# A curvature layer's channel boundary: x into other buffers, and the mixes and the strip's edges in another order

**Profiler page.** The page is one execution under the profiler, slowest core; times in us unless marked ns, Lnnn a source line. Parts: engine busy times, 40 slices in busy tenths (PEclk is TensorE's granted clock), DMA queues, the critical chain, the costliest instruction groups (busy, mean ns, idle before and its releaser), DMA issues. The chain is left out here.

```text
span 37302.3 us, 503229 instructions
## 1 busy us (share of the span) xinstructions
PE 33074.8 (89%) x184242; PEld 24703.3 (66%) x184242; DVE 27860.4 (75%) x21612; ACT 26203.0 (70%) x21895; POOL 3862.8 (10%) x3524
## 2 busy tenths in 40 slices
PE   8999999999988888888888888888888888888888
PEld 5666666556676766767676676766767676676765
DVE  5666666662588888888888888888888888888844
ACT  5555555554287877878787787877878787787842
POOL 0000000000011111111111111111111111111100
PEclk9999999999999999999999999999999999999999
DMA  1111111115866666666666666666666666666668
GB/s 20 20 20 20 20 20 21 20 18 180 249 118 121 118 122 123 118 122 117 123 117 124 123 117 123 117 122 124 118 121 118 121 118 123 123 117 123 117 191 258
DMA packets 1105290, 4012.31 MB, mean 108 GB/s; under 512 B 99648, under 2 KB 597952, under 8 KB 763840
## 3 DMA queue, kind: packets, MB, share of 16 engines
q0 software_dynamic: 706560, 2849.55, 40.0%
q1 hardware_dynamic: 359200, 877.37, 9.1%
q10 hardware_dynamic: 38272, 269.24, 2.5%
HBM read 719.58 MB, written 405.28 MB: 30 GB/s over the span
## 5 line engine op out<-in xcount | busy, mean ns | idle before, releaser
L1041 PE MATMUL l_ps<-l_hi,l_mats 128*128 128x510 f32 x46240 | 13195.8, 400 | 3556.2 <-ACT l_d_uyy L1070 2110.2
L1041 PE MATMUL l_ps<-l_lo,l_mats 128*128 128x510 f32 x46240 | 13065.6, 397 | 0.0
L1041 PEld LDWEIGHTS l_ps<-l_hi,l_mats 128*128 128x128 f32 x46240 | 8804.6, 192 | 5827.3 <-ACT l_d_uyy L1070 2230.0
L1041 PEld LDWEIGHTS l_ps<-l_lo,l_mats 128*128 128x128 f32 x46240 | 8820.3, 191 | 2047.2
L500 DVE TENSOR_REDUCE l_top<-l_ps 128x8 f32<-128x512 f32 x2048 | 1407.9, 687 | 2695.8 <-PE l_ps L240 2695.3
L1252 DVE SCALAR_TENSOR_TENSOR l_d_uxx<-l_d_uxx,l_scl,l_d_uy 128x2040 f32<-128x2040 f32 (+1 forms) x800 | 1618.0, 2022 | 1876.2 <-DMA l_d_uxx<-l_uxy 1757.5
L1092 ACT ACTIVATE l_d_uy<-l_g,l_cst 128x2040 f32<-128x2040 f32 (+1 forms) x800 | 1396.5, 1746 | 2282.2 <-DVE l_g L1208 2282.2
L358 ACT ACTIVATE l_pt<-l_ps 128x512 f32<-128x512 f32 x2048 | 1220.4, 596 | 1831.8 <-PE l_ps L253 1828.6
L269 PE MATMUL l_ps<-l_pt,l_vz 128*32 128x64 f32 x32768 | 2196.6, 220 | 0.0
L240 PE MATMUL l_ps<-l_kz,l_qz 128*64 128x256 f32 x16384 | 2195.2, 390 | 0.0
L1178 POOL DMA_DIRECT2D l_u<-l_d_uxx x800 | 966.2, 1208 | 11114.4 <-DVE l_d_uxx L812 10017.9
(11 more groups left out here) (169 smaller groups left out, 52294.6 us busy)
## 6 DMA issues: line engine op xcount, KB each, us to landing
l_uy<-l_ux POOLq DMA_DIRECT2D x640, 1024.0 KB, 7.5
l_d_uxx<-l_uxy POOLq DMA_DIRECT2D x640, 1024.0 KB, 10.0
l_d_ux<-l_uy POOLq DMA_DIRECT2D x640, 1024.0 KB, 9.4
l_u<-l_d_uxx POOLq DMA_DIRECT2D x640, 1020.0 KB, 8.0
l1a_in<-planes SPq DMA_DIRECT2D x85, 1028.0 KB, 4.8
l1b_in<-planes SPq DMA_DIRECT2D x85, 1028.0 KB, 10.5
l3a_in<-planes SPq DMA_DIRECT2D x85, 1028.0 KB, 4.8
l3b_in<-planes SPq DMA_DIRECT2D x85, 1028.0 KB, 11.0
```

The source lines that it names most:

```text
L1041: mm = nc.tensor.matmul(psum[:, banks(k, o).start + j, 0:NW], mats[:, int(k == STRIP_KIND), index[vert, f / div], :], part[b][:, j, 2 + x: ...
```

**Timings so far.**

| | before |
|---|---|
| time, median of 3 | 37307.34 us |
| the profiled execution: its time / its span | 37304.08 us / 37302.3 us |
| TensorE busy / VectorE busy / ScalarE busy | 33074.8 us (89%) / 27860.4 us (75%) / 26203.0 us (70%) |
| curvature matmuls, first to last start | 10136.2 to 35606.8 us |
| accumulating DMAs (queue q0) | 2849.55 MB, 40.0% of the 16 DMA engines' span |
| other loads and stores (queue q1) | 877.37 MB, 9.1% of the 16 DMA engines' span |

**Reference program.**

```python
def step(u, _):
    ux, uy, uxx, uxy, uyy = _derivs(u)        # Sobel stencils, each clipped to +-10
    g2 = ux * ux + uy * uy
    denK = jnp.maximum(1.0 + g2, EPS)
    K = jnp.clip((uxx * uyy - uxy * uxy) / (denK * denK + EPS), -5.0, 5.0)
    denH = jnp.sqrt(1.0 + g2 + EPS)
    H = ((1.0 + uy * uy) * uxx - 2.0 * ux * uy * uxy + (1.0 + ux * ux) * uyy) / (2.0 * denH ** 3 + EPS)
    H = jnp.clip(H, -5.0, 5.0)
    diff = jnp.clip(alpha * K + beta * H, -1.0, 1.0)
    u = u + DT * diff
    u = jnp.pad(u[:, :, 1:-1, 1:-1], ((0, 0), (0, 0), (1, 1), (1, 1)), mode='edge')
    return (u, None)
u, _ = jax.lax.scan(step, x, None, length=10)
return 0.7 * u + 0.3 * x
```

**Modification.** x of chunks 0 and 1 is loaded into the uxy and uyy buffers of chunk 2 (before: its ux and uxx), x of chunks 2 and 3 into those of chunk 3; SyncE waits for VectorE's operation "k" of that chunk (before: its edges, which follow a whole chunk later). The mixes of chunks 0 and 1 stand at the end of chunk 2, that of chunk 2 at the end of chunk 3, ahead of the low part of the next channel's chunk 0; that of chunk 3 stays in the middle of the strip. The low part of the next channel's chunk 1 comes right behind the strip's sum. Then follow the clips of the next channel's chunk 0, the strip's edges, that chunk's gradient operations, and the strip's mix.

```diff
@@ -931,7 +931,7 @@
 
 
 
-    X_AT = {0: ("ux", 2), 1: ("uxx", 2), 2: ("ux", 3), 3: ("uxx", 3)}
+    X_AT = {0: ("uxy", 2), 1: ("uyy", 2), 2: ("uxy", 3), 3: ("uyy", 3)}
     x_buffer = [der[slot[user]][name] for name, user in X_AT.values()] + [x_strip]
 
     block = es.enter_context(nc.Block())
@@ -992,7 +992,7 @@
             load(x_strip, STRIP_KIND, g, x_in[STRIP_KIND], inside)
             for ks in ((0, 1), (2, 3)):
                 for k in ks:
-                    sp.wait_ge(edged, edges_at(g, (STEPS - 1) * KINDS + X_AT[k][1]))
+                    sp.wait_ge(dve_done, dve_at("k", g, (STEPS - 1) * KINDS + X_AT[k][1]))
                     load(x_buffer[k], k, g, x_in[k], inside)
                 for k in ks:
                     a = 0 if k == 0 else HALO
@@ -1245,8 +1245,9 @@
             low("clips")
             if not last:
                 clip_derivs(g, s1, k1, ["uy", "uyy"])
-            for k0 in mixes:
-                mix(g, k0)
+            if k == STRIP_KIND:
+                for k0 in mixes:
+                    mix(g, k0)
             dve.wait_ge(det, added_at(g, c))
             dve.wait_ge(act_done, act_at("inv_k", g, c))
             nc.vector.scalar_tensor_tensor(out=uxx, in0=uxx, scalar=scl[:, 6:7], in1=uy,
@@ -1267,8 +1268,8 @@
             add_and_clip(nc, uxx, uxx, ux, -0.01, 0.01).then_inc(dve_done, 1)
             if not last:
                 gradient(g, c + 1, k1)
-            else:
-                edges(g, c, k)
+                for k0 in mixes:
+                    mix(g, k0)
             if more and k >= STRIP_KIND - 1:
                 split_lo(g + 1, 0, k - (STRIP_KIND - 1))
 
@@ -1308,21 +1309,25 @@
             split_lo(0, 0, k)
 
         def channel(g, more):
-            clip_derivs(g, 0, 0, CLIPS)
-            gradient(g, 0, 0)
             for k in range(KINDS):
                 chunk(g, 0, k, first=k == 0)
             with dve.Fori(1, STEPS - 1) as s:
                 for k in range(KINDS):
                     chunk(g, s, k)
-            for k in range(3):
+            for k in range(2):
                 chunk(g, STEPS - 1, k, last_step=True)
-            chunk(g, STEPS - 1, 3, last_step=True, more=more, mixes=(0, 1))
-            chunk(g, STEPS - 1, STRIP_KIND, last=True, last_step=True, mixes=(2, 3))
+            chunk(g, STEPS - 1, 2, last_step=True, mixes=(0, 1))
+            chunk(g, STEPS - 1, 3, last_step=True, more=more, mixes=(2,))
+            chunk(g, STEPS - 1, STRIP_KIND, last=True, last_step=True, more=more, mixes=(3,))
+            if more:
+                clip_derivs(g + 1, 0, 0, CLIPS)
+            edges(g, (STEPS - 1) * KINDS + STRIP_KIND, STRIP_KIND)
+            if more:
+                gradient(g + 1, 0, 0)
             mix(g, STRIP_KIND)
-            if more:
-                split_lo(g + 1, 0, 1)
-
+
+        clip_derivs(0, 0, 0, CLIPS)
+        gradient(0, 0, 0)
         if CHANNELS > 1:
             with dve.Fori(0, CHANNELS - 1) as g:
                 channel(g, True)
```

**Predicted.** A chain of waits at the boundary between channels was taken to bound the kernel. Some 24 us at each of 15 boundaries, 360 us, plus some 15 us at the last channel's end gave 36930 us (36740 to 37110, 8 in 10).

**Outcome.** The edit hardly moved the run time (-0.49%).

| | before | after |
|---|---|---|
| time, median | 37309.8 us (6 runs, 37303.26 to 37320.78) | 37130.36 us (6 runs, 37115.7 to 37138.0) |
| ratio to before, 95% interval | | 0.9951 [0.9938, 0.9964] |
| the profiled execution: its time / its span | 37304.08 / 37302.3 us | 37138.0 / 37136.2 us |
| channel period (chunk 0's first operation to that of the next channel), mean of 15 | 1597.13 us | 1585.69 us |
| of it: last step's chunk 0 to the next channel's chunk 0 | 215.05 us | 206.80 us |

A forecast was written before the change was run, and what follows sets the result against it.

The forecast's parts named there:

- x of chunks 0 and 1 can leave at 13244.7, both are mixed near 13268: Channel boundary: x leaves at 13244.7, when "k" of chunk 2 ends; both chunks expected mixed near 13268.
- u lands near 13288: Channel boundary: the next channel's u, loaded after mix and store, expected landed near 13288; before, only at 13308.5.
- TensorE starts near 13307, 8 us earlier: Channel boundary: with the low part behind chunk 2's mix, TensorE starts near 13307, 8 us earlier than 13315.5.
- From TensorE's start to chunk 0: 36.3 us of copies, then 6 us more: Next channel's beginning: 36.3 us to the last copy's end, about 6 us for last clip and gradient; chunk 0 near 13350.
- The strip's two waits are hidden behind the copies: VectorE near the channel's end: waits of 11.44 us (strip's update) and 12.43 us (bottom row) become hidden.
- the 23.9 us: VectorE, ahead of the next channel's clips: the strip's waits for its update (11.44 us) and bottom row (12.43 us) together.
- Chunk 1's low part is worth a few us: Next channel's beginning: chunk 1's low part is ready earlier too, worth a few us.
- 15 us at the last channel's end: End of the last channel: some 15 us gained there, beside the 15 boundaries' 360 us.
- The strongest way to the other side: Rival at the boundary: low part 30 us later than thought, 8 us more per boundary, 37430 us; slower given 0.05.

**Why the prediction was right in direction and too large.**

The forecast was 36930 us (36740 to 37110); measured were 37130.36 us, 179 us less than before where some 375 were forecast.

**The main cause of the measured gain** is the strip's place on VectorE. Before, two waits at the channel's end, 11.4 us for the strip's update and 12.4 us for its bottom row, stood ahead of the next channel's clips and of its chunk 1's low part. The clips began at 13362.28, 10.6 us after ScalarE's last copy had ended, and TensorE stood still for chunk 1's low part for 13.5 us, besides its gap of 70 us at the boundary. After, the last clip begins as the last copy ends, and the 13.5 us are gone. With the strip's order (and chunk 1's low part) changed alone, the kernel took 37166.67 us (ratio 0.9964) and the channel period fell from 1597.1 to 1588.4 us, while TensorE's gap stayed at 69.7 us. With only the loads and mixes of x moved, it took 37223.99 us (period 1591.4 us): the bottom row is then issued earlier (104.5 instead of 107.9 us after the last matmul), and its wait fell from 12.4 to 3.6 us. The two halves work on the same waits and do not add up. Of the full change's 11.4 us per channel, 8.3 lie at the boundary and 3.8 in the next channel's first step, less some tenths elsewhere.

**The main cause of the shortfall** is that TensorE's start at the boundary, forecast 8 us earlier, did not move: the gap was 69.7 us before and 69.4 after. What came last was the accumulating DMA that VectorE's operation "k" of chunk 3 waits for; the low part that TensorE needs stands behind that "k". It landed 13.4 us later than before (48.8 against 35.4 us after the last matmul), in two parts of about the same size. It was issued 6.7 us later, since the mixes of chunks 0 and 1 now stand ahead of chunk 3 on VectorE; no run took this part away. And it took 21.8 us to land instead of 15.1, because of the shape of the stores. A DMA lands in shares, 16 for a load of 128 rows. A store of 124 rows has four landings in the trace, and the DMAs behind it, accumulating ones too, have the last four of their 16 shares late. With these stores cut into 112 and 12 rows, the changed kernel took 36976.91 us instead of 37130.36, the accumulation landed in 15.2 us, and TensorE's gap fell to 60.8 us. The rest of the shortfall is some 6 us per boundary between TensorE's start and the next channel's chunk 0, and 15 us at the last channel's end.

Point by point:

- *x of chunks 0 and 1 can leave at 13244.7, both are mixed near 13268.* Right: they left at 13244.6 and 13245.2, and both mixes were done at 13265.
- *u lands near 13288.* Nearly: 13293. But its first twelve shares were there at 13272; the last four, behind chunk 1's store with its four landings, came 21 us later.
- *TensorE starts near 13307, 8 us earlier.* This step failed: it started where it had. The forecast saw the low part behind the mix of chunk 2 and let x of chunk 2 set the time. That x was there in time. The forecast put the accumulation for chunk 3's "k", which stands further ahead on VectorE, at nothing: it was issued 6.7 us later and took 22 us to land instead of 15, and "k" waited 19.05 us for it. With the low part moved ahead of that "k", the gap fell to 52.5 us, but the channel only by 4.8 us, as the strip's own accumulations were late too, again with their last four shares (86.9 us against 78.3 for the twelfth).
- *From TensorE's start to chunk 0: 36.3 us of copies, then 6 us more.* The copies were right (36.5 us). The 6 us for the last clip and the gradient were mis-sized; behind the last copy the trace has 14.3: an idle 2.5 us of ScalarE, 3.7 us for its squares of ux and uy, which the gradient needs and the sum left out, 4.4 for the gradient, 1.1 for the strip's mix, 2.4 idle on VectorE. From TensorE's start to chunk 0 it was 49.7 us, 57.6 before.
- *The strip's two waits are hidden behind the copies.* Right; there is no wait left ahead of its edges and its mix. But the 23.9 us did not all come back, since the copies, the squares and the gradient then set the time.
- *Chunk 1's low part is worth a few us.* Right: the first step fell from 157.5 to 153.7 us, also with the strip's half alone (153.6), and not with only x moved (157.3).
- *15 us at the last channel's end.* Wrong: from the last step's chunk 0 to the strip's mix it was 185.7 us before and 185.6 after. With the stores cut as well it was 166.1, and 175.3 with the stores cut on the kernel before: the 124-row stores held it up there too.
- *The strongest way to the other side: x collides with the accumulating DMAs, the mixes hold VectorE, and the low part comes late.* It happened in part: TensorE's start came 8 us later than forecast, and the mixes at the end of chunk 2 had their share in it. But what the accumulating DMAs collided with was the stores, in the last four shares.

That does not mean that the change is worth what was forecast once the stores are mended. On the kernel before, cutting the stores alone gave 36999.78 us, a gap of 62.3 us and a bottom row that is waited for 1.9 us instead of 12.4. Cut stores with the whole change gave 36976.91 us; the intervals of the two overlap, and what the change adds, some 18 us against the kernel before in each case, is not clear of the noise. So the change mostly moved work around waits that a store's row count had made.

Open is how much of the 12.6 us that chunk 3's "k" still waits with the stores cut comes from the two stores and the two loads of u beside its accumulation; no run took those away. An estimate: with the stores cut it took 15.2 us to land, and the median of all accumulations into uxx in that trace is 10.0 us, so the traffic beside it makes some 5 us. Open too is what TensorE's start would gain if the mixes of chunks 0 and 1 stood behind chunk 3's first operations.

**What to carry to other kernels.**

Look at the landings of a DMA share by share before moving its issue: where most land together and a few much later, look for a DMA of an awkward row count ahead of them, as here the store of 124 rows with four landings. While it stood there, moving the transfers earlier only moved the collision. Cut such a transfer into row counts that spread over more shares (112 + 12 rows had 16 and 12 landings here, 124 had four); that was worth 311 us by itself, more than the reordering of buffers, mixes and edges. When an operation is moved behind another on an engine that runs in program order, the chain to price is all that stands ahead of it there, with each wait, and not only the transfer that the move is about.

**What the runs showed of the hardware.**

A store of 124 rows (about 1 MB) took from 19.8 to 40.1 us after the last matmul (medians of the 15 boundaries of the kernel after), one of 126 rows from 16.3 to 21.1, and the same 124 rows cut into 112 and 12, issued from 19.8 on, were there at 25.0. DMAs of other queues lag with it: the accumulating DMA, which GpSimd issues, had 12 shares there at 39.4 and the last at 48.8 us.

The 2.5 us that ScalarE and the 2.4 us that VectorE idle on "issue" at a channel's end stand where their loops go round. In that stretch of the kernel after, the instruction queue (q14) moves 4 packets of 8 KB, two at 13351.9 and 13354.3 and two at 13363.6 and 13366.2:

```profile
q14 instruction: 4, 0.03, 0.7%
```

Before, four such packets stand at 13354.3 to 13362.8, the first two under the strip's wait for its bottom row; VectorE idled 0.28 us on "issue" there, and ScalarE waited for VectorE anyway. So a wait that is taken away may uncover such loads; with the strip's order changed alone ScalarE idled 5.84 us there. That the packets cause the idle times is argued from where they stand, and no run shows it. The Trainium skill, "Runtime: NRT & Kernel Launch", section "Instruction fetch mechanics", says that a taken branch out of the instructions at hand forces a fetch by DMA before execution goes on; the trace agrees as far as the packets stand at the two idle times.
